# Second layer's attentions: all tanh sums on GpSimd, one 512-wide exponential per group, layer norms applied by GpSimd, two query banks

## The chip, the cores and the metric

The kernel runs on one core of a Trainium2 chip. The metric is the device time of one execution in microseconds (us), lower is better. The engines are named as in the profile: PE (TensorE matmul, with PEld its weight loads), DVE (VectorE), ACT (ScalarE), POOL (GpSimd) and SP (SyncE, which here only issues DMAs).

## The reference

A decoder of two layers on x of shape (64, 128, 128): 64 sequences of 128 rows of 128 numbers, after each sublayer a residual and a layer norm. Layer 0 is an attention, a cross attention and a butterfly network; layer 1 is an attention of 16 heads with 64 numbers each, a second cross attention of the additive kind, and a mixture of 8 experts. The change touches the two attentions of layer 1 alone. In short, per sequence x (128 x 128) with text terms of 77 tokens:

```
s_h  = x Wq_h (x Wk_h)^T / 8 + causal mask          16 heads
p_h  = exp(s_h - max) / sum
y    = norm(x + concat_h(p_h x Wv_h) Wo)
rho[s, t]  = w . tanh(W y[s] + txt[t]) + term[t]     77 tokens, 128 numbers each
q    = softmax over t of rho
g_k  = tanh(sum_t q[t] term_k[t] + b_k)              k = 0, 1
x'   = norm(y + y * g_0 + g_1)
```

The sum W y[s] + txt[t] for all s and t is 128 x 77 x 128 numbers per sequence, and so is the tanh.

## The kernel before, in words

`attentions_1` handles one sequence per round, 64 sequences in a software pipeline. Each engine has its own written-out program; `rounds` (L43) calls the engine's `body(i, u, on)` for rounds i = 0 to 64 + lag: 12 rounds are written out, 52 are a loop of four rounds per turn, the last ones are written out again. `on(k)` says whether the sequence i - k exists. A body runs through four slots c = 0 to 3, one for each group of four heads. The order within an engine is the order of the code, and engines wait for each other by semaphores only.

A group of four heads goes through these steps, each on a 128 x 512 tile: PE makes the turned queries into the bank `pP` (L1342), DVE copies them to `tT` (L1580), PE makes the scores into one of two banks `pS` (L1353, L1355), DVE takes the row maximum (L1601), ACT takes the exponential of one head at a time, with its sum, into `p` (L1474, four instructions and four reads of the accumulator), DVE inverts the sums (L1594), POOL multiplies (L1694), PE transposes (L1365), DVE or ACT copies (L1608, L1511), PE multiplies with the values (L1377). The bank `pP` also receives the values (L1347). The output projection is L1435, the residual L1614, the layer norm L105, L115, L134, L138, L145.

The additive attention of a sequence follows six rounds behind. The 77 tokens are cut into five chunks (16, 16, 16, 16, 13). The sums are made by DVE for chunks 0 and 3 (L1567) and by POOL for chunks 1, 2 and 4 (L1681) into buffers `args`; ACT takes the tanh into buffers `th` (L1483); PE reduces with the weight w (L1392) into the bank `pR`. DVE copies that out (L1587), PE turns it (L1416), DVE adds the term and takes the maximum (L1657, L1660), ACT the exponential, DVE the weighted sums (L1641, L1643), ACT the gates (L1550), DVE z and z2 (L1627, L1631) and the second norm.

SP loads each sequence, the text terms of each sequence, and last (L60, `load_ahead`) the weights of the experts that the next sublayer uses; its program ends only when these have landed, and the next sublayer begins when all five engines have ended.

Of the kernel before, what the change touches and what calls it, by code (L numbers as in the profile page):

```python
# [13 lines left out]
S = 128  # L14
# [1152 lines left out]
def attentions_1(nc, sem, n, x_all, ident, A, weights, ahead, context):  # L1167

    HQ = 4
    SCALE = float(DQ) ** -0.5
    BEHIND = 4
# [3 lines left out]
    ON_POOL = (1, 2, 4)  # L1188
    NB = T2P // 4
    R = NB // 4  # L1190
    PEEL_1 = 12
    with ExitStack() as ctx:
# [26 lines left out]
        pS = [bank(f"s_pS{k}") for k in range(2)]  # L1219

# [6 lines left out]
        s_s, s_nm, s_ex, s_rd, s_pn, s_tp, s_mix = (sem(f"s_{k}") for k in (  # L1227
            "scores", "negmax", "exp", "rden", "probs", "probsT_in_psum", "mixed"))
        s_pT = [sem(f"s_probsT{k}") for k in range(2)]
        s_yT, s_op, s_y = sem("s_yT_ready"), sem("s_out_in_psum"), sem("s_y_ready")  # L1230


        wz = sb("t_wz", [D, 63])
        rows, rowsT, feat = pair("t_xs", [S, D]), pair("t_xT", [D, S]), pair("t_feat", [D, S])
        txt = [sb(f"t_txt{k}", [D, T2P]) for k in range(4)]
        terms = [sb(f"t_terms{k}", [S, 3, T2P]) for k in range(4)]
        args = [sb(f"t_args{k}", [D, TC, S]) for k in range(4)]
        th = [sb(f"t_th{k}", [D, TC, S]) for k in range(3)]
# [4 lines left out]
        z, z2 = pair("t_z", [S, 1, D]), pair("t_z2", [S, 1, D])  # L1243
        norm_c = norm_parts(sb, sem, "t")
        pR = bank("t_pR")
        pN = bank("t_pN")

        c_set, c_zero = sem("t_set"), sem("t_zeroed")
        c_x, c_t = ([sem(f"t_{m}{k}") for k in range(2)] for m in ("loaded", "terms_loaded"))
        c_xp, c_xT, c_fg = (sem(f"t_{k}") for k in ("xT_in_psum", "xT", "proj_in_psum"))  # L1250
        c_feat = sem("t_feat_ready")
        c_sumd, c_sump = sem("t_sums_vector"), sem("t_sums_gpsimd")
        c_th, c_red = sem("t_tanh"), sem("t_reduced")
        c_rs, c_rt, c_rho, c_mx, c_ex = (sem(f"t_{k}") for k in ("rho_copied", "rho_turned", "rho_ready", "negmax", "exp"))
# [8 lines left out]


        BUFFER = {0: (0, 5), 3: (1, 5), 1: (2, 2), 2: (3, 5), 4: (2, 3)}

        def sums_ready(eng, t, k):

            if k in ON_POOL:
                eng.wait_ge(c_sump, 3 * t + ON_POOL.index(k) + 1)  # L1270
            else:
                eng.wait_ge(c_sumd, 2 * t + k // 3 + 1)

        def terms_loaded(eng, t, par):
            eng.wait_ge(c_t[par], landed(t, par) * 2)

        def buffer_free(eng, t, k):

            if awaited(NCH * t + k - BUFFER[k][1] + 1):
                eng.wait_ge(c_th, NCH * t + k - BUFFER[k][1] + 1)  # L1280

# [3 lines left out]
        def _(sp):  # L1285
            sp.wait_ge(c_zero, 5)

            def body(i, u, on):
                par = u % 2
                q = 1 - par  # L1290
                if on(0):
                    if awaited(i - 1):
                        sp.wait_ge(s_xp, i - 1)
                    sp.dma_start(xs[par][:], x_all[:, bass.ds(i, 1), :].rearrange("s b d -> s (b d)")).then_inc(s_x[par], 16)
                if on(BEHIND):
                    t = i - BEHIND
                    if not isinstance(t, int):
                        for value in (t - 1, t + 1):
                            sp.to_reg(value)
                    sp.wait_ge(norm["normed"], t + 1)  # L1300
                    if awaited(t - 1):
                        sp.wait_ge(c_xp, t - 1)
                    sp.dma_start(rows[par][:], x_all[:, bass.ds(t, 1), :].rearrange("s b d -> s (b d)")).then_inc(c_x[par], 16)
                if on(BEHIND + 1):
                    t = i - BEHIND - 1
                    in_registers(sp, 2 * (t - 3), 3 * (t - 3))
                    if awaited(2 * (t - 3)):
                        sp.wait_ge(c_acc, 2 * (t - 3))
                    if awaited(3 * (t - 3)):
                        sp.wait_ge(c_sump, 3 * (t - 3))  # L1310
                    if awaited(2 * (t - 3)):
                        sp.wait_ge(c_sumd, 2 * (t - 3))
                    sp.dma_start(txt[(u + 3) % 4][:, 0:T2], txt_all[:, bass.ds(t, 1), :].rearrange("d b t -> d (b t)")).then_inc(c_t[q], 16)
                    sp.dma_start(terms[(u + 3) % 4][:, :, 0:T2], row_all[bass.ds(t, 1), :, :].broadcast_to([S, 3, T2])).then_inc(c_t[q], 16)
            rounds(sp, n, BEHIND + 1, body, PEEL_1)
# [3 lines left out]
        def _(pe):  # L1319
# [11 lines left out]
            def turn_queries(a, q, c):  # L1331
                if c == 0:
                    pe.wait_ge(s_xT, a + 1)

                if c in (0, 3):
                    if awaited(4 * a + c):
                        pe.wait_ge(s_tT, 4 * a + c)
                else:
                    if awaited(2 * a + c):
# [884 lines left out]
```

## Time and profile before

| what | value |
|---|---|
| median of 3 runs | 3646.58 us (3645.49 to 3646.68) |
| the profiled execution's own time | 3650.66 us |
| its span in the trace | 3648.9 us |
| first transposition of `attentions_1` (L1458) | at 1377.0 us |
| start of the next sublayer | at 3086.0 us |
| busy in 1800 to 2800 us | DVE 92 to 93%, PE 90 to 91%, ACT 73%, POOL 60% |

The span is the time from the first to the last instruction in the trace; 1.8 us lie around it. The sublayer of the change is 1709 us of it. Its busy shares are read from a table of stretches: each engine's busy time in it divided by its length. A high share says only that the engine had work, not that others waited for it.

### The profile page before, as it was taken

What the parts mean: (1) busy time and instruction counts of PE and PEld (TensorE: products, weight loads), DVE (VectorE), ACT (ScalarE), POOL (GpSimd) and SP (SyncE); (2) the same over time, 40 slices, a digit from 0 to 9 for tenths busy, and PEclk for the clock granted to TensorE, in tenths of its full rate; (3) what the DMA queues carried; (4) which work ended last, traced back from release to release, by engine and by line L of the source; (5) the groups of instructions that cost most, each with busy time, mean ns of one, the idle gap of its engine ahead of it and who ended that gap; (6) DMA issues with size and microseconds to landing.
All of it is one profiled execution on the core that took longest, in us unless ns stands there. A gap on an engine that the chain in (4) does not pass through costs nothing. (4 is left out here: it accounts for less than half of the span.)

```text
span 3648.9 us, 75780 instructions
## 1 busy us (share of the span) xinstructions
PE 3130.1 (86%) x21777; PEld 2121.6 (58%) x21777; DVE 2814.2 (77%) x5119; ACT 2163.2 (59%) x6152; POOL 2042.0 (56%) x1982
## 2 busy tenths in 40 slices
PE   6999999999786499999998989899999886399993
PEld 3555555555563368666666666666666653377772
DVE  5888888888677654899999999999999996234444
ACT  4666666666574235877777777777777774033331
POOL 4667667666335212865656565666665664375335
PEclk9999999999898799999999999999999995599996
DMA  1100000002114110000000000000000002033332
GB/s 48 47 4 4 5 4 5 4 5 80 66 39 147 62 45 10 14 11 14 11 12 10 13 10 13 10 13 10 13 10 13 10 11 54 23 108 95 84 86 70
DMA packets 167618, 118.08 MB, mean 32 GB/s; under 512 B 49483, under 2 KB 152459, under 8 KB 167179
## 3 DMA queue, kind: packets, MB, share of 16 engines
q1 hardware_dynamic: 149248, 92.70, 9.5%
q0 software_dynamic: 8192, 16.79, 1.5%
q10 hardware_dynamic: 9995, 6.54, 0.6%
q8 instruction: 66, 1.08, 0.1%
q14 instruction: 117, 0.96, 0.1%
HBM read 58.87 MB, written 36.14 MB: 26 GB/s over the span
## 5 line engine op out<-in xcount | busy, mean ns | idle before, releaser
L1483 ACT ACTIVATE t_th<-t_args 128x2048 f32<-128x2048 f32 (+1 forms) x320 | 593.2, 1856 | 303.6 <-DVE t_args L1567 289.3
L1681 POOL TENSOR_TENSOR t_args<-t_feat,t_txt 128x2048 f32<-128x2048 f32 (+1 forms) x192 | 659.9, 3438 | 15.0 <-ACT t_th L1483 15.0
L1567 DVE TENSOR_TENSOR t_args<-t_feat,t_txt 128x2048 f32<-128x2048 f32 x128 | 647.4, 5058 | 4.3 <-issue 1.1
L1694 POOL TENSOR_TENSOR s_pn<-s_p,s_rden 128x512 f32<-128x512 f32 x256 | 268.2, 1048 | 644.5 <-DVE s_rden L1594 644.5
L478 ACT ACTIVATE a_pe<-a_pS,a_nmx 128x128 f32<-128x128 f32 x1024 | 290.8, 366 | 284.5 <-DVE a_nmx L416 284.2
L1474 ACT ACTIVATE s_p<-s_pS,s_nm 128x128 f32<-128x128 f32 x1024 | 364.4, 380 | 28.4 <-DVE s_nm L1601 28.4
L1392 PE MATMUL t_pR<-t_th,t_wz 128*32 128x512 f32 (+1 forms) x2560 | 350.4, 623 | 30.4 <-ACT t_th L1483 29.0
L566 POOL TENSOR_TENSOR a_kr<-a_kT,a_hmask 64x1024 f32<-64x1024 f32 x128 | 277.8, 2170 | 123.0 <-ACT a_kT L506 118.0
L1342 PEld LDWEIGHTS s_pP_<-s_xT,s_wa 128*128 128x128 f32 x2048 | 256.6, 196 | 112.2 <-issue 108.6
L301 PE MATMUL a_pS<-a_kr,a_ql 128*128 128x512 f32 x512 | 272.1, 613 | 34.2 <-ACT a_pe L478 27.9
L1342 PE MATMUL s_pP_<-s_xT,s_wa 128*128 128x128 f32 x2048 | 285.5, 283 | 1.5 <-ACT s_v L1504 1.1
L1355 PEld LDWEIGHTS s_pS<-s_xT,s_tT 128*128 128x128 f32 x2048 | 268.9, 191 | 9.6
L1355 PE MATMUL s_pS<-s_xT,s_tT 128*128 128x128 f32 x2048 | 269.9, 275 | 0.0
L1347 PE MATMUL s_pP_<-s_wv,s_xT 128*128 128x512 f32 x256 | 149.4, 667 | 137.8 <-DVE s_tT L1580 137.8
L411 DVE COPY_PREDICATED a_pS<-a_beside,a_bs 128x512 f32<-128x512 uint32 x256 | 244.0, 953 | 24.6 <-issue 3.0
L305 PE MATMUL a_pU<-a_kr,a_qu 128*128 128x512 f32 x512 | 262.6, 594 | 0.0
L1580 DVE COPY s_tT<-s_pP_ 128x512 f32<-128x512 f32 x256 | 174.8, 683 | 67.7 <-PE s_pP_ L1342 65.2
L1474 ACT ACTIVATION_READ_ACCUMULATOR s_p<-s_pS,s_nm 128x1 f32 x1024 | 223.8, 219 | 0.0
L2080 DVE TENSOR_TENSOR e_h<-e_sg,e_pU 128x344 f32<-128x344 f32 x160 | 81.8, 511 | 166.3 <-PE e_pU L1911 159.8
L406 DVE COPY_PREDICATED a_pS<-a_above,a_pU 128x512 f32<-128x512 uint32 x256 | 177.5, 693 | 34.0 <-PE a_pU L305 32.3
L1961 ACT ACTIVATE e_sg<-e_pG 128x344 f32<-128x344 f32 x160 | 73.2, 457 | 218.7 <-PE e_pG L1907 218.6
L416 DVE TENSOR_REDUCE a_nmx<-a_pS 128x4 f32<-128x512 f32 x256 | 177.0, 692 | 23.5
(281 smaller groups left out, 7269.9 us busy)
## 6 DMA issues: line engine op xcount, KB each, us to landing
e_rows_in<-a_blank SPq DMA_DIRECT2D x20, 512.0 KB, 5.3
e_xb<-e_rows_in SPq DMA_DIRECT2D x40, 256.0 KB
e_rows_out<-e_yb SPq DMA_DIRECT2D x40, 256.0 KB, 2.4
t_terms<-t_row_all SPq DMA_DIRECT2D x64, 115.5 KB, 3.8
b_wu<-in_L_ffn_up_weights SPq DMA_DIRECT2D x9, 512.0 KB, 4.4
b_wd<-in_L_ffn_down_weights SPq DMA_DIRECT2D x9, 512.0 KB, 6.0
a_xs<-x_all SPq DMA_DIRECT2D x64, 64.0 KB, 1.8
c_xs<-x_all SPq DMA_DIRECT2D x64, 64.0 KB
```

What stands on the lines that cost most here:

```text
L301: nc.tensor.matmul(pS[c % 2][:], ql[par][:, g, :], kr[par][:, c * 512:(c + 1) * 512], start=True, stop=True)
L305: nc.tensor.matmul(pU[:], qu[par][:, g, :], kr[par][:, c * 512:(c + 1) * 512], start=True, stop=True).then_inc(s_su, 1)
L478: last = nc.scalar.activation(pe_[c][:, j * S:(j + 1) * S], pS[c % 2][:, j * S:(j + 1) * S], ACT.Exp, bias=nmx[c][:, j:j + 1])
L566: nc.gpsimd.tensor_tensor(heads(kr[par][r, g * 1024:(g + 1) * 1024], 8), spread(kT[par][r, :], 8, 1), spread(hmask[r, :], S, 2), ALU.mult) ...
L1342: last = nc.tensor.matmul(pP[:, j * S:(j + 1) * S], wa[:, HQ * c + j, :], xT[q][:], start=True, stop=True)
L1355: last = nc.tensor.matmul(pS[c % 2][:, j * S:(j + 1) * S], tT[c % 2][:, j * S:(j + 1) * S], xT[par][:], start=False, stop=True, skip_group ...
L1392: last = nc.tensor.matmul(pR[32 * j:32 * j + 32, 0:w * S], wz[:, 31 - r:63 - r], th[TH[k]][:, b0:b0 + w, :].rearrange("p t f -> p (t f)"), ...
L1474: last = nc.scalar.activation(p[c][:, j * S:(j + 1) * S], pS[c % 2][:, j * S:(j + 1) * S], ACT.Exp, bias=nm[c % 2][:, j:j + 1], accum_out= ...
L1483: nc.scalar.activation(th[TH[k]][:, 0:nt, :], args[BUFFER[k][0]][:, 0:nt, :], ACT.Tanh).then_inc(c_th, 1)
L1567: nc.vector.tensor_tensor(args[BUFFER[k][0]][:, 0:nt, :], spread(feat[par][:], nt, 1), spread(txt[ring][:, t0:t0 + nt], S, 2), ALU.add).th ...
L1681: nc.gpsimd.tensor_tensor(args[BUFFER[k][0]][:, 0:nt, :], spread(feat[par][:], nt, 1), spread(txt[ring][:, t0:t0 + nt], S, 2), ALU.add).th ...
L1694: nc.gpsimd.tensor_tensor(heads(pn[cc % 2][:], HQ), heads(p[cc][:], HQ), spread(rden[cc][:], S, 2), ALU.mult).then_inc(s_pn, 1)
```

## The change

All five chunks of sums go to POOL, each into a buffer of its own, where the tanh is taken in place. The softmax of the 16 heads stays in the score bank: DVE takes the maximum and subtracts it in place, ACT takes one exponential over all four heads in place, DVE sums, inverts and multiplies into `pn`. POOL no longer multiplies the probabilities; it applies both layer norms (subtract, multiply), adds z2 and multiplies the weighted terms. ACT makes z and all copies of `pT`. There are two banks for queries, `pP[0]` for groups 0 to 2 and `pP[1]` for group 3 and the values; in return the rows of the additive attention, which had a bank `pN`, share the bank `pM` with four other users, and `middle_free` makes each wait until the one before has been read. POOL writes the normed rows to a tile of their own, PE reads them there, and SP writes them to `x_all` by DMA; SP does the same with the result, waits for the last of these, and then calls `load_ahead`.

```diff
-        pX, pO, pC = pM[:, 0:S], pM[:, 128:128 + D], pM[:, 256:256 + T2P]
-        pT_, pY, pP = (bank(f"s_p{k}_") for k in "TYP")
+        pX, pO, pC, pF = pM[:, 0:S], pM[:, 128:128 + D], pM[:, 256:256 + T2P], pM[:, 336:336 + S]
+        pT_, pY = bank("s_pT_"), bank("s_pY_")
+        pP = [bank(f"s_pP{k}") for k in range(2)]
...
+        READERS = ((c_rho, LAG_RHO), (s_xT, 0), (c_xT, LAG_ROWS), (s_y, LAG_Y), (c_feat, LAG_ROWS))
+
+        def middle_free(eng, i, use):
+
+            for k in range(1, len(READERS) + 1):
+                done, lag = READERS[use - k]
+                t = i - lag - (1 if use - k < 0 else 0)
+                if not isinstance(t, int) or 0 <= t < n:
+                    eng.wait_ge(done, t + 1)
+                    return
...
+                if on(LAG_Z):
+                    t = i - LAG_Z
+                    in_registers(sp, t + 1)
+                    sp.wait_ge(norm_c["normed"], t + 1)
+                    sp.dma_start(x_all[:, bass.ds(t, 1), :].rearrange("s b d -> s (b d)"), xo[q][:]).then_inc(c_out[q], 16)
+            rounds(sp, n, LAG_Z, body, PEEL_1)
+            for k in range(2):
+                sp.wait_ge(c_out[k], 16 * (n // 2))
             load_ahead(sp, s_ahead, ahead)
...
             def scores(x, par, c):
                 pe.wait_ge(s_tT, 4 * x + c + 1)
                 if awaited(4 * x + c - 1):
-                    pe.wait_ge(s_ex, 4 * x + c - 1)
+                    pe.wait_ge(s_pn, 4 * x + c - 1)
...
+                    if c == 2 and on(LAG_Y):
+                        t = i - LAG_Y
                         pe.wait_ge(s_yT, 2 * t + 2)
-                        if on(0):
-                            pe.wait_ge(s_xT, i + 1)
-                        if awaited(t):
-                            pe.wait_ge(s_y, t)
+                        middle_free(pe, i, 3)
                         for m in range(8):
                             last = nc.tensor.matmul(pO, yT[q][:, m, :], wo[:, m, :], start=(m == 0), stop=(m == 7))
...
+                    if c == 3 and on(LAG_ROWS):
+                        t = i - LAG_ROWS
+                        pe.wait_ge(c_xT, t + 1)
+                        middle_free(pe, i, 4)
+                        nc.tensor.matmul(pF, wf[:], rowsT[q][:], start=True, stop=True).then_inc(c_fg, 1)
...
             def exps(x, c):
-                act.wait_ge(s_nm, 4 * x + c + 1)
...
-                for j in range(HQ):
-                    last = nc.scalar.activation(p[c][:, j * S:(j + 1) * S], pS[c % 2][:, j * S:(j + 1) * S], ACT.Exp,
-                                                bias=nm[c % 2][:, j:j + 1], accum_out=den[c][:, j:j + 1])
-                last.then_inc(s_ex, 1)
+                act.wait_ge(s_sub, 4 * x + c + 1)
+                nc.scalar.activation(pS[c % 2][:], pS[c % 2][:], ACT.Exp).then_inc(s_ex, 1)
+
+            def tanh(t, k):
+                act.wait_ge(c_sum, NCH * t + k + 1)
+                nc.scalar.activation(args[k][:], args[k][:], ACT.Tanh).then_inc(c_th, 1)
...
+            def below_max(x, c):
+                s3 = heads(pS[c % 2][:], HQ)
+                dve.wait_ge(s_s, 4 * x + c + 1)
+                nc.vector.tensor_reduce(nm[c % 2][:], s3, AX, ALU.max).then_inc(s_nm, 1)
+                dve.wait_ge(s_nm, 4 * x + c + 1)
+                nc.vector.tensor_tensor(s3, s3, spread(nm[c % 2][:], S, 2), ALU.subtract).then_inc(s_sub, 1)
+
+            def normalise(x, c):
+                s3 = heads(pS[c % 2][:], HQ)
+                dve.wait_ge(s_ex, 4 * x + c + 1)
+                nc.vector.tensor_reduce(den[c % 2][:], s3, AX, ALU.add).then_inc(s_den, 1)
+                dve.wait_ge(s_den, 4 * x + c + 1)
+                nc.vector.reciprocal(rden[c % 2][:], den[c % 2][:]).then_inc(s_rd, 1)
+                dve.wait_ge(s_rd, 4 * x + c + 1)
+                if awaited(4 * x + c - 1):
+                    dve.wait_ge(s_tp, 4 * x + c - 1)
+                nc.vector.tensor_tensor(heads(pn[c % 2][:], HQ), s3, spread(rden[c % 2][:], S, 2), ALU.mult).then_inc(s_pn, 1)
...
+            def norm_put(parts, centred, t, par, out, y):
+
+                if awaited(t - 1):
+                    pool.wait_ge(parts["normed"], t - 1)
+                nc.gpsimd.tensor_tensor(centred[par][:], y, parts["mv"][par][:, 0, 0:1].broadcast_to([S, D]),
+                                        ALU.subtract).then_inc(parts["centred"], 1)
+                pool.wait_ge(parts["rstd_done"], t + 1)
+                pool.wait_ge(parts["centred"], t + 1)
+                nc.gpsimd.tensor_tensor(out[par][:], centred[par][:], parts["rstd"][par][:, 0:1].broadcast_to([S, D]),
+                                        ALU.mult).then_inc(parts["normed"], 1)
```

The order of the instructions on POOL in one round of the loop, before (two of the four slots; `t_args` are the sums, `s_pn` the normed probabilities):

```order
L1694 TENSOR_TENSOR s_pn<-s_p,s_rden 128x512
L40 ISA
L134 TENSOR_SCALAR s_vare<-s_mv 128x1
L138 TENSOR_TENSOR s_rstd<-s_vare,s_power 128x1
L1275 ISA
L1280 REGISTER_ALU
L1681 TENSOR_TENSOR t_args<-t_feat,t_txt 128x2048
L1691 REGISTER_ALU
L1693 REGISTER_ALU
L1694 TENSOR_TENSOR s_pn<-s_p,s_rden 128x512
```

And in the changed kernel, from the first norm's last step to the second norm (`t_xs` and `t_xo` are the normed rows, `t_z` is z2):

```order
L1646 TENSOR_TENSOR t_xs<-s_yc,s_rstd 128x128
...
L1635 TENSOR_TENSOR t_args<-t_feat,t_txt 128x2048
L1634 REGISTER_ALU
L1635 TENSOR_TENSOR t_args<-t_feat,t_txt 128x2048
...
L1668 TENSOR_TENSOR t_z<-t_z,x_all 128x128
L1675 TENSOR_TENSOR t_scr<-t_ex,t_terms 128x154
...
L1635 TENSOR_TENSOR t_args<-t_feat,t_txt 128x2048
L1634 REGISTER_ALU
L1635 TENSOR_TENSOR t_args<-t_feat,t_txt 128x2048
L134 TENSOR_SCALAR t_vare<-t_mv 128x1
L138 TENSOR_TENSOR t_rstd<-t_vare,t_power 128x1
```

POOL had a step of the softmax in each slot, and now has none; its wide sums went from three to five a round, with z2 and the weighted terms between them.

The order on PE in the changed kernel's third and fourth slot, where it uses the shared bank `s_pM` three times (rows turned, output projection, projection of the rows):

```order
L1402 MATMUL s_pM<-ident,t_xs 128x128
L1350 MATMUL s_pT_<-ident,s_pn 128x128 x4
L1417 ISA
L1420 MATMUL s_pM<-s_wo,s_yT 128x128 x8
...
L1341 MATMUL s_pS<-s_xT,s_tT 128x128 x4
...
L1350 MATMUL s_pT_<-ident,s_pn 128x128 x4
...
L1362 MATMUL s_pY_<-s_pT,s_v 64x128 x4
...
L1428 MATMUL s_pM<-t_xT,t_w 128x128
```

And the same two uses by the rows before, in a bank of their own (`t_pN`), in the second slot of the round:

```order
L1422 REGISTER_ALU
L1423 MATMUL t_pN<-t_xT,t_w 128x128
L1360 REGISTER_ALU
L1365 MATMUL s_pT_<-ident,s_pn 128x128 x4
L1377 MATMUL s_pY_<-s_pT,s_v 64x128 x4
```

The projection of the rows moved from the second slot to the end of the fourth, and it and the output projection now each follow another user of the same bank.

The end of SP's program for this sublayer, before (`e_wg`, `e_wu` and the three small ones are the experts' weights, L1192 leaves the sublayer):

```order
L1303 DMA t_xs<-x_all 128x128
L1313 DMA t_txt<-t_txt_all 128x77
L1314 DMA t_terms<-t_row_all 128x3x77
L1313 DMA t_txt<-t_txt_all 128x77
L1314 DMA t_terms<-t_row_all 128x3x77
L60 DMA e_wr<-in_L_ffn_Ws 128x8
...
L60 DMA e_wg<-in_L_ffn_Wg 128x8x344
L60 DMA e_wu<-in_L_ffn_Wu 128x8x344
L1192 UNCONDITIONAL_BRANCH
```

And in the changed kernel:

```order
L1283 DMA t_terms<-t_row_all 128x3x77
L1293 DMA x_all<-t_xo 128x128 x5
L60 DMA e_wr<-in_L_ffn_Ws 128x8
...
L60 DMA e_wg<-in_L_ffn_Wg 128x8x344
L60 DMA e_wu<-in_L_ffn_Wu 128x8x344
L1179 UNCONDITIONAL_BRANCH
```

The experts' weights stood behind the last load of the terms; now they stand behind the last five stores of the result.

## Rows read from the trace of the kernel before

**Rows 1.** Stretches: length, busy us of PE, PEld, DVE, ACT, POOL, clock, DMA, GB/s.

```profile
2359.00:2385.00 26.00, 23.01 (x188) 16.19 (x188) 25.01 (x34) 19.24 (x53) 15.82 (x11) 1.00 0.06 11
...
1499.00:1521.40 22.40, 22.40 (x192) 16.01 (x188) 17.48 (x30) 18.54 (x49) 18.59 (x10) 1.00 0.08 15
```

**Rows 2.** Timeline (start, us, engine, line): residual of sequences 0, 4, 5, 61.

```profile
1424.62 0.28 DVE L1614 TENSOR_TENSOR s_y<-s_pM,x_all 128x128 f32<-128x128 f32 x1
...
1498.95 0.28 DVE L1614 TENSOR_TENSOR s_y<-s_pM,x_all 128x128 f32<-128x128 f32 x1
...
1521.36 0.28 DVE L1614 TENSOR_TENSOR s_y<-s_pM,x_all 128x128 f32<-128x128 f32 x1
...
2981.85 0.28 DVE L1614 TENSOR_TENSOR s_y<-s_pM,x_all 128x128 f32<-128x128 f32 x1
```

**Rows 3.** Waits, 2200 to 2720 us (20 rounds): total, times, longest.

```profile
ACT t_th L1483 <- DVE t_args L1567: 98.1, 41, 3.7
PE s_pP_ L1347 <- DVE s_tT L1580: 50.1, 33, 2.2
```

**Rows 4.** Timelines: sums on POOL and DVE, and DVE's product beside a sum.

```profile
2213.62 3.68 POOL L1681 TENSOR_TENSOR t_args<-t_feat,t_txt 128x2048 f32<-128x2048 f32 x1
...
2213.82 3.58 DVE L1643 CUSTOM_DVE_ANT_0 t_scr<-t_ex,t_terms 128x77 f32<-128x77 f32 x1
...
2219.41 2.97 POOL L1681 TENSOR_TENSOR t_args<-t_feat,t_txt 128x1664 f32<-128x1664 f32 x1
...
2219.46 5.07 DVE L1567 TENSOR_TENSOR t_args<-t_feat,t_txt 128x2048 f32<-128x2048 f32 x1
```

**Rows 5.** Timelines: DVE's step with one input in PSUM while POOL sums.

```profile
1474.70 2.96 POOL L1681 TENSOR_TENSOR t_args<-t_feat,t_txt 128x1664 f32<-128x1664 f32 x1
...
1476.53 0.28 DVE L1614 TENSOR_TENSOR s_y<-s_pM,x_all 128x128 f32<-128x128 f32 x1
```

**Rows 6.** Groups, 1500 to 2900 us: shapes, count, busy us, mean ns.

```profile
L1681 POOL TENSOR_TENSOR t_args<-t_feat,t_txt 128x2048 f32<-128x2048 f32 x108 | 391.7, 3627 | 0.0
...
L1601 DVE TENSOR_REDUCE s_nm<-s_pS 128x4 f32<-128x512 f32 x215 | 142.0, 660 | 7.2 <-PE s_pS L1355 7.2
...
L1580 DVE COPY s_tT<-s_pP_ 128x512 f32<-128x512 f32 x215 | 146.6, 682 | 19.0 <-PE s_pP_ L1342 16.8 <-PE s_pS L1355 2.1
...
L1483 ACT ACTIVATE t_th<-t_args 128x2048 f32<-128x2048 f32 x215 | 413.2, 1922 | 253.3 <-DVE t_args L1567 253.3
...
L1498 ACT COPY s_yT<-s_pY_ 128x512 f32<-128x512 f32 x108 | 65.1, 603 | 0.0
```

**Rows 7.** POOL's timeline: a layer norm's root, then a sum.

```profile
2203.82 0.22 POOL L134 TENSOR_SCALAR s_vare<-s_mv 128x1 f32<-128x1 f32 x1
...
2204.66 3.61 POOL L1681 TENSOR_TENSOR t_args<-t_feat,t_txt 128x2048 f32<-128x2048 f32 x1
```

**Rows 8.** Groups, 300 to 1100 us: POOL's products in the first layer.

```profile
L600 POOL TENSOR_TENSOR a_pr<-a_ql,a_kT 64x127 f32<-64x127 f32 x90 | 40.1, 445 | 71.4 <-DVE a_ql L450 67.8
...
L566 POOL TENSOR_TENSOR a_kr<-a_kT,a_hmask 64x1024 f32<-64x1024 f32 x89 | 195.6, 2198 | 75.9 <-ACT a_kT L506 72.3
```

**Rows 9.** PE's timeline, fourth slot: scores, probabilities turned, values mixed.

```profile
2222.43 1.05 PE L1355 MATMUL s_pS<-s_xT,s_tT 128*128 128x128 f32 x8
...
2223.32 0.60 PE L1365 MATMUL s_pT_<-ident,s_pn 128*128 128x128 f32 x4
...
2223.85 0.66 PE L1377 MATMUL s_pY_<-s_pT,s_v 128*64 128x128 f32 x8
```

**Rows 10.** DMA issues (KB, us to landing); timelines at the sublayer's end.

```profile
a_xs<-x_all SPq DMA_DIRECT2D x64, 64.0 KB, 1.8
...
3031.24 0.48 SPq L60 DMA_DIRECT2D e_wr<-in_L_ffn_Ws  x1
...
3084.58 0.34 DVE L145 TENSOR_SCALAR x_all<-t_z,t_mv,t_rstd 128x128 f32<-128x128 f32 x1 [1.06 <-POOL t_rstd L138]
```

**Rows 11.** Stretch in which the experts' weights finish landing, columns as in 1.

```profile
3042.00:3045.00 3.00, 2.58 (x16) 0.56 (x10) 1.30 (x3) 1.78 (x1) 3.00 (x1) 0.71 0.55 189
```

More of the change, by code:

```diff
@@ L1402, in body @@
                         turn_queries(i - 1, q, c)
+                    if c == 0 and on(LAG_RHO):
+                        t = i - LAG_RHO
+                        pe.wait_ge(c_rs, t + 1)
+                        middle_free(pe, i, 0)
+                        for k in range(4):
+                            last = nc.tensor.matmul(pC[:, k * NB:(k + 1) * NB], rho_s[:, k, :], picked, start=True, stop=True)
+                        last.then_inc(c_rt, 1)
                     lag, cc = back(c, 1)
@@ L1553, in body @@
-                    if on(BEHIND + 2):
-                        tanh(i - BEHIND - 2, par, c if c < 3 else 4)
-            rounds(act, n, BEHIND + 4, body, PEEL_1)
+                    if c == 3 and on(LAG_ROWS):
+                        t = i - LAG_ROWS
+                        act.wait_ge(c_fg, t + 1)
+                        if awaited(NCH * (t - 1)):
+                            act.wait_ge(c_sum, NCH * (t - 1))
+                        nc.scalar.copy(feat[q][:], pF).then_inc(c_feat, 1)
+                    if c == 3 and on(LAG_SUMS):
+                        tanh(i - LAG_SUMS, 2)
@@ L1557, in _ @@
+            rounds(act, n, LAG_Z, body, PEEL_1)
         @block.vector
@@ L1702, in _ @@
-            rounds(pool, n, BEHIND + 5, body, PEEL_1)
+                if on(LAG_NORM):
+                    t = i - LAG_NORM
+                    norm_root(nc, pool, norm, t, par)
+                    if awaited(t - 1):
+                        pool.wait_ge(c_xp, t - 1)
+                    if awaited(t - 1):
+                        pool.wait_ge(c_kept[par], landed(t - 2, par))
+                    norm_put(norm, yc, t, par, rows, y[par][:, 0, :])
+                if on(LAG_SUMS):
+                    sums(i - LAG_SUMS, par, (u + 2) % 4, 0)
+                    sums(i - LAG_SUMS, par, (u + 2) % 4, 1)
@@ new lines, in body @@
+                if on(LAG_Z):
+                    t = i - LAG_Z
+                    pool.wait_ge(c_z, t + 1)
+                    if awaited(t - 1):
+                        pool.wait_ge(norm_c["normed"], t - 1)
+                    nc.gpsimd.tensor_tensor(z2[q][:, 0, :], z[q][:], x_all[:, bass.ds(t, 1), :].rearrange("s b d -> s (b d)"),
+                                            ALU.add).then_inc(c_z2, 1)
+                if on(LAG_RHO):
+                    t = i - LAG_RHO
+                    pool.wait_ge(c_ex, t + 1)
+                    if awaited(t - 1):
+                        pool.wait_ge(c_acc, t - 1)
+                    nc.gpsimd.tensor_tensor(scr[par][:], spread(ex[par][:], 2, 1), terms[u][:, 1:3, 0:T2], ALU.mult).then_inc(c_mul, 1)
@@ new lines, in body @@
+                if on(LAG_SUMS):
+                    sums(i - LAG_SUMS, par, (u + 2) % 4, 2)
+                    sums(i - LAG_SUMS, par, (u + 2) % 4, 3)
+                if on(LAG_Z):
+                    t = i - LAG_Z
+                    norm_root(nc, pool, norm_c, t, q)
+                    if awaited(t - 1):
+                        pool.wait_ge(c_out[q], landed(t - 2, q))
+                    norm_put(norm_c, zc, t, q, xo, z2[q][:, 0, :])
+                if on(LAG_SUMS):
+                    sums(i - LAG_SUMS, par, (u + 2) % 4, 4)
@@ L1705, in experts_1_weights @@
+            rounds(pool, n, LAG_Z, body, PEEL_1)
 def experts_1_weights(sb, A):
```

419 lines of the change are left out of this document (164 added, 255 removed).

## The prediction

> **What bounds the kernel now.** I read the table of stretches first, to see which engine is full. In a loop round DVE is busy 25.01 of 26 us and PE 23.01 [rows 1]. Then the timeline, for the pace: sequence 5's residual starts at 1521.36 and sequence 61's at 2981.85, so 56 rounds take 1460.5 us, 26.08 each [rows 2]. Then the waits, for what PE and ACT stand for. Over 20 rounds PE waits 50.1 us for DVE's copy of the queries and ACT 98.1 us for DVE's sums [rows 3]. So DVE sets the pace, with the copy queued behind its sums.
>
> Why DVE is full stands in the order of time. POOL's sum starts at 2219.41 and takes 2.97. DVE's starts 0.05 later and takes 5.07, which is 2.92 of waiting and 2.15 of work. A product of 77 columns beside a POOL sum takes 3.58 [rows 4]. Two such DVE sums a round are some 10.4 us for 4.3 of work. The opposite case decides the change's worth: DVE's residual, one input in PSUM and one in SBUF, runs in its usual 0.28 in the middle of a POOL sum [rows 5].
>
> What PE needs without waits is read where DVE is not yet in its way: between the residuals of sequences 4 and 5 a round takes 22.41 us with PE busy all 22.40 at clock 1.00, and 192 matmuls against 188 in a loop round [rows 1, 2]. PE's floor is 22.4. At most 26.08 - 22.4 = 3.7 us a round, 206 us, can come out of the steady rounds.
>
> **The change, per round.**
>
> DVE loses both sums, four copies to ACT and POOL, both norm applications, z, z2 and the narrow products. It gains per group a subtraction, a sum and a multiplication, each 128 x 512. The nearest rows are the reduction of that tile, 0.66, and the copy out of PSUM, 0.68 [rows 6]. The new steps have at most one SBUF input, so I give them 0.68 and no wait [rows 5]. Per group: copy 0.68, maximum 0.66, subtraction 0.68, sum 0.66, inverse 0.16, product 0.68, together 3.5; four groups 14.1; the other steps, none longer than 0.7, are 3. DVE has 17.1 us of work.
>
> ACT trades 16 small exponentials and their reads for four of 128 x 512, which I price like its copy of that size, 0.60, and takes two copies more. Five tanh are 4 x 1.92 plus 1.6, exponentials 2.4, eight copies 4.8, the rest 3: 19.5 us against 19.24 [rows 1, 6]. That the exponential writes PSUM has no row; at 0.3 or 1.0 us each ACT would still be at 18.3 to 21.1, below PE.
>
> POOL has five sums, 4 x 3.63 plus 2.97 = 17.5 [rows 4, 6]; two roots from 2203.82 to 2204.66, 0.84 each [rows 7]; and six products of 128 to 154 columns, which lie between the 0.445 of 127 columns on 64 partitions and the mean 2.2 of the wide one [rows 8]. I take 0.45, the nearest in width. In all 17.5 + 1.7 + 2.7 = 21.9 us. POOL fits under 22.4 only just, and it must also find its inputs ready.
>
> PE's matmuls stay the same, 22.4, but two new waits enter by the shared bank. Fourth slot: the projection of the rows waits for the residual. From the end of the scores DVE needs 0.2 to start, then 0.66, 0.68 and 0.28, 1.9 with gaps; PE has only the turning and mixing in between, 0.53 and 0.58 by their distances [rows 6, 9]. That is 0.85, with the copy of the reduced terms before it 1.0. Third slot: the output projection waits for ACT's copy of the turned rows, which stands behind a tanh of 1.92. Laid out slot by slot, ACT enters the third slot 0.6 after PE, has a copy and the tanh first (0.5 and 1.8 from start to start) and then the copy of the rows, 0.25: ready 3.15 after PE's slot began. PE gets there after queries 0.95, scores 1.1 and two turnings 0.7, at 2.75. That is 0.4; with ACT one copy later it is 1.0; it can also be 0. I take 0.6. Behind both waits stand the mixing and the reductions, all of which the pace counts. So the round is 22.4 + 1.0 + 0.6 = 24.0 us, bounded by 22.4 (no wait) and 26.1 (POOL, below). The old wait for the copy of the queries goes: between two copies DVE now has 3 us of softmax, 5 in the slot with the residual, and PE's slot is 5.6. POOL starts its round about 1 us late, after the second layer norm's statistics, and then waits some 2 us at z2 for ACT's z; 21.9 + 2 is again 24, so nothing is late beyond PE.
>
> Steady part: 56 x (26.08 - 24.0) = -116.5 us.
>
> The start. Without sums the pace was set by PE. Now it is the turn through the two score banks, since scores wait for the product of two groups before: scores 1.3, maximum, subtraction, sum, inverse and product 2.84, gaps 0.3, together 4.4 a group, 17.7 a round and 18.6 with the residual's steps. From sequence 0 to 5 the rounds took 96.7 us [rows 2]; now 2 x 18.6 + 22 + 2 x 24 = 107, +10. The three rounds before add 5. Start: +15.
>
> The end. From sequence 61's residual to the next sublayer it was 3086.0 - 2981.85 = 104.2 us, because the sums were shared between two engines [rows 2]. Now POOL alone has five more rounds: 2 to begin, 3 x 21.9 and 2 x 20.2 (no first norm) = 108. Then thirteen short steps from the last tanh to the last norm, 12. Then SP. The store of the last result, 1.8 to land [rows 10] with 0.3 to start. Only then are the experts' weights issued. Their first issue was at 3031.24 and their last bytes landed halfway through the stretch 3042 to 3045, at 3043.5: 12.3 us [rows 10, 11]. They were hidden by 41 us of rounds; now nothing hides them. Leaving costs 1.1. In all 108 + 12 + 2.1 + 12.3 + 1.1 = 135.5, +31. If the weights' landing were hidden by something after all, it would be +19; if the start of the chain were slower, +40.
>
> Sum: -116.5 + 15 + 31 = -70.5 us. The profiled execution took 3650.66 (span 3648.9), so 3580.2; the median of the runs is 4.1 lower, 3646.58, which makes 3576.
>
> One rule of the Trainium skill speaks against the change. The page "GPSIMD Engine Reference", section "3.1 Elementwise — side-by-side cycle accounting", gives 4497 ns for a sum of 2048 fp32 columns on GpSimd. By that five sums would be an estimated 21.6 us and POOL's round 26, no faster than now. This trace has 108 such sums with a mean of 3.63, so the measurement decides.
>
> **The rivals.**
>
> POOL becomes the bound, and the kernel is slower. Place: the five sums and two norms in one program on POOL. Price: POOL's product of 1024 columns in the first layer averages 2.198, while the sums of 1664 and 2048 columns (2.97 and 3.61, 1.67 ns a column) would put it at 1.9, 16% less [rows 4, 7, 8]. Sums 16% longer, and the narrow products 0.2 longer, make 17.5 x 1.16 + 1.7 + 3.9 = 25.9, and with the late start 26.5: 56 x 0.4 + 46 = +68, 3715. It decides from 26.08 - 46 / 56 = 25.26 us a round on. For it: POOL's waits between its steps are only guessed, and it has 2 us of slack. Against it: DVE no longer holds POOL up. The Trainium skill's figure above would lead to the same place.
>
> The shared bank costs nothing, as ACT and DVE run ahead. Round 22.6, the end and start as above: -195 + 46 = -149, 3498. For it: DVE has 7 us of slack. Against it: the residual follows the scores of its own slot, which no slack shortens.
>
> The change doesn't do what it says: DVE's eight wide steps on PSUM are held by POOL's sums after all. Each meets a sum seven times in ten and waits half of it, 1.8: 10 us more on DVE, 27 to 28 us a round, over 3750. Rows 5 speak against it, and DVE's reductions beside sums keep their mean of 0.66 [rows 6].
>
> **Chances.** The forecast, a round of 23.4 to 24.9 us, 0.60 (3543 to 3627). No cost of the bank 0.14. POOL or another engine between 25 and 25.26 us a round 0.06. POOL the bound 0.17. DVE held by POOL 0.03. What a measurement can tell from no change is 0.2%, 7 us. Faster by more than that 0.74, within it 0.06, slower 0.20. The range leaves out the lowest and the highest tenth: 3500 to 3670; the likeliest case's own is 3543 to 3627.
>
> **What would show it.** The residual's distance in the loop at 24.0 (under 23 or over 25 and the step on the two waits is wrong). PE's largest waits before the projection of the rows, for the residual, and before the output projection, for ACT's copy. DVE's subtraction and product at 0.68 with no tail beside sums. POOL busy 90% with sums at 3.6, and its narrow products at 0.45. The three stretches: start +15, end +31, with the experts' weights issued after the last store and all engines idle for some 12 us. If the loop's round stays at 26 or more, the prediction is wrong.

## The result, and the profile after

The changed kernel takes 3693.52 us (median, 3690.05 to 3694.27) against 3646.63 for the kernel before in the same session: a ratio of 1.0125, 95% interval 1.0107 to 1.0142. It is 1.3% slower, where I had forecast 3576 and a range up to 3670. The profiled execution has a span of 3692.2 us against 3648.9, so 43.3 us are to be found.

The pace is read from the residual again, as in [rows 2]. Its timeline in the kernel after (start us, duration us, engine, line):

```profile
1529.30 0.28 DVE L1596 TENSOR_TENSOR s_y<-s_pM,x_all 128x128 f32<-128x128 f32 x1
...
1838.85 0.28 DVE L1596 TENSOR_TENSOR s_y<-s_pM,x_all 128x128 f32<-128x128 f32 x1
...
1863.12 0.28 DVE L1596 TENSOR_TENSOR s_y<-s_pM,x_all 128x128 f32<-128x128 f32 x1
...
2994.58 0.28 DVE L1596 TENSOR_TENSOR s_y<-s_pM,x_all 128x128 f32<-128x128 f32 x1
```

From sequence 5 to 61 the 56 rounds take 1465.3 us, 4.8 more than before. But they are not alike. 43 of them take 24.27 or 24.28 us, as the two rows in the middle show, and the last 24.11. The other 12 take 32.9 to 33.9. They are exactly four rounds apart, and the loop's body is four rounds: each turn back to the top of the loop makes the next round some 8.8 us longer, 105.9 us in all. Without these the steady part is 1465.3 - 105.9 = 1359.4 against 1460.5 before, that is -101.1 us.

What happens in the long round stands in TensorE's timeline, at one of the turns:

```profile
1810.81 1.64 PE L1323 MATMUL s_pP<-s_xT,s_wa 128*128 128x128 f32 x6 [3.00 <-issue]
1813.97 0.79 PE L1323 MATMUL s_pP<-s_xT,s_wa 128*128 128x128 f32 x2 [1.52 <-issue]
1814.55 1.73 PE L1393 MATMUL s_pM<-ident,t_rho_s 128*128 128x20 f32 x8
```

and in the stretches around it, columns as in [rows 1]:

```profile
1810.00:1812.00 2.00, 1.19 (x5) 1.20 (x6) 0.00 (x0) 1.94 (x2) 2.00 (x2) 0.56 0.40 73
1812.00:1816.00 4.00, 2.48 (x13) 2.19 (x12) 0.69 (x1) 0.00 (x0) 1.71 (x1) 0.50 0.01 1
1816.00:1820.00 4.00, 4.00 (x13) 2.46 (x12) 1.51 (x3) 0.00 (x0) 0.00 (x0) 0.50 0.00 0
1820.00:1824.00 4.00, 4.00 (x35) 2.00 (x35) 1.72 (x5) 2.28 (x4) 2.57 (x1) 0.94 0.02 4
```

L1323 is the first matmul of the body. TensorE stands 3.00 us before it and 1.52 us after six of its eight products, and what it waits for is "issue": no semaphore and no data that the profile shows. From within the first standstill on the granted clock is 0.50, the lower of the two levels (1.2 GHz): by the shares of the first and the last stretch from about 1810.3 to 1820.5. In it the eight matmuls of a group's scores take 1.91 us (at 1816.51), where they take 1.05 afterwards (at 1824.49). TensorE works 8.2 us of that time and loses half of them, 4.1. With the 4.5 us of standing these are 8.6, and this round is 32.92 - 24.28 = 8.6 us too long.

The waits of TensorE over all 56 rounds (1529.30 to 2994.58 us: total, times, longest) put it first:

```profile
PE s_pP L1323 <- issue: 60.6, 24, 3.3
PE s_pM L1428 <- DVE s_y L1596: 48.3, 56, 0.9
PE s_pM L1420 <- ACT t_xT L1488: 18.0, 56, 0.3
```

The second and third are the two shared-bank waits of the forecast, 0.86 and 0.32 us each. The wait for the copy of the queries of [rows 3] is gone. In [rows 1] the long stretch had DVE at 25.01 of 26 us; now DVE has 16.10 of 24 (columns as in [rows 1]):

```profile
1840.00:1864.00 24.00, 22.82 (x192) 15.95 (x188) 16.10 (x33) 16.54 (x26) 20.97 (x16) 1.00 0.07 14
```

And the groups (1500 to 2900 us), which answer to [rows 6]:

```profile
L1635 POOL TENSOR_TENSOR t_args<-t_feat,t_txt 128x2048 f32<-128x2048 f32 x213 | 764.7, 3608 | 94.8 <-PE t_pR L1377 94.8
...
L1547 DVE TENSOR_TENSOR s_pS<-s_pS,s_nm 128x512 f32<-128x512 f32 x213 | 149.0, 699 | 7.3
...
L1545 DVE TENSOR_REDUCE s_nm<-s_pS 128x4 f32<-128x512 f32 x213 | 146.8, 689 | 125.4 <-PE s_pS L1341 125.4
L1445 ACT ACTIVATE s_pS<-s_pS 128x512 f32<-128x512 f32 x213 | 124.6, 585 | 249.8 <-DVE s_pS L1547 249.1
...
L1668 POOL TENSOR_TENSOR t_z<-t_z,x_all 128x128 f32<-128x128 f32 x52 | 23.8, 458 | 146.9 <-ACT t_z L1513 146.9
L1642 POOL TENSOR_TENSOR s_yc<-s_y,s_mv 128x128 f32<-128x128 f32 x53 | 21.1, 399 | 0.0
```

The clue to the standstill is a line on DMA queues that I had passed over. Queue, kind, packets, MB, share; first the kernel before:

```profile
q8 instruction: 66, 1.08, 0.1%
```

then the kernel after:

```profile
q8 instruction: 174, 2.85, 0.3%
```

A packet of q8 is 16 KB. By the packets' times the trace before has none between 1695 and 2968 us, that is in the loop; the trace after has nine in each turn of 105.9 us, to the end of the loop. The trace before records 49,100 instructions of TensorE (weight loads, products and the sequencer's own; an fp32 product is four). 32,204 of them repeat a turn of a loop, so the program has 16,896, and 66 packets x 256 = 16,896. So a packet is 256 instructions of TensorE, the kernel before fetches each block once, and the kernel after fetches its loop again at each turn. Why it is nine packets a turn, where the body lies in eight blocks, no run shows.

The end, in SyncE's timeline and its stretch:

```profile
3117.01 0.33 SPq L60 DMA_DIRECT2D e_wr<-in_L_ffn_Ws  x1
...
3131.02 0.34 SPq L1810 DMA_DIRECT2D e_hide<-in_hide  x1
```

```profile
3117.30:3131.00 13.70, 0.00 (x0) 0.00 (x0) 0.00 (x0) 0.00 (x0) 0.00 (x0) 0.50 0.61 207
```

No engine works while the experts' weights land. From sequence 61's residual to the next sublayer it is 136.4 us, +32.2. The start is +7.9: sequence 5's residual stands at 1529.30 against 1521.36 [rows 2]. 7.9 - 101.1 + 105.9 + 32.2 = 44.9. The next sublayer itself is 1.7 us shorter (561.2 against 562.9), which leaves the 43.3 of the spans.

### The profile page after: what moved, and what is told of

Same layout as the page of the kernel before. It is cut to its first block and busy times, and to the rows that moved or that the text cites. A ratio compares the mean times of both kernels' runs of the same rounds, so it can differ in the third digit from the quotient of the medians.

```text
span 3692.2 us, 73337 instructions
## 1 busy us (share of the span) xinstructions
PE 3149.8 (85%) x21777; PEld 2128.6 (58%) x21777; DVE 2329.8 (63%) x5183; ACT 2027.6 (55%) x4552; POOL 2372.2 (64%) x2238
## 5 line engine op out<-in xcount | busy, mean ns | idle before, releaser
L1635 POOL TENSOR_TENSOR t_args<-t_feat,t_txt 128x2048 f32<-128x2048 f32 (+1 forms) x320 | 1108.6, 3480 | 95.9 <-PE t_pR L1377 95.9
L1449 ACT ACTIVATE t_args<-t_args 128x2048 f32<-128x2048 f32 (+1 forms) x320 | 595.2, 1860 | 37.6 <-POOL t_args L1635 37.6
L1569 DVE COPY s_tT<-s_pP 128x512 f32<-128x512 f32 x256 | 177.0, 692 | 414.7 <-PE s_pP L1323 413.9
L1323 PEld LDWEIGHTS s_pP<-s_xT,s_wa 128*128 128x128 f32 x2048 | 259.8, 198 | 225.5 <-issue 224.2
L1323 PE MATMUL s_pP<-s_xT,s_wa 128*128 128x128 f32 x2048 | 312.8, 297 | 61.0 <-issue 60.6
L1377 PE MATMUL t_pR<-t_args,t_wz 128*32 128x512 f32 (+1 forms) x2560 | 340.8, 607 | 25.2 <-ACT t_args L1449 15.2
L1445 ACT ACTIVATE s_pS<-s_pS 128x512 f32<-128x512 f32 x256 | 149.7, 585 | 302.4 <-DVE s_pS L1547 301.5
L1545 DVE TENSOR_REDUCE s_nm<-s_pS 128x4 f32<-128x512 f32 x256 | 176.5, 689 | 150.0 <-PE s_pS L1341 150.0
L2092 POOL DMA_INDIRECT e_rows_in<-x_all,e_slot x128 | 124.0, 969 | 102.8 <-DVE e_slot L2011 64.1
L1521 ACT COPY s_pT<-s_pT_ 128x512 f32<-128x512 f32 x256 | 149.9, 586 | 73.1 <-PE s_pT_ L1350 73.1
```

Of the source, the lines that this page charges most:

```text
L1323: last = nc.tensor.matmul(pP[c // 3][:, j * S:(j + 1) * S], wa[:, HQ * c + j, :], xT[q][:], start=True, stop=True)
L1377: last = nc.tensor.matmul(pR[32 * j:32 * j + 32, 0:w * S], wz[:, 31 - r:63 - r], args[k][:, b0:b0 + w, :].rearrange("p t f -> p (t f)"), s ...
L1449: nc.scalar.activation(args[k][:], args[k][:], ACT.Tanh).then_inc(c_th, 1)
L1635: nc.gpsimd.tensor_tensor(args[k][:], spread(feat[par][:], nt, 1), spread(txt[ring][:, t0:t0 + nt], S, 2), ALU.add).then_inc(c_sum, 1)
```

## The experiments

The runs were made in three sessions, in which the kernel before took 3648.5, 3646.4 and 3647.2 us (medians), so some 2 us between two runs say nothing. Each ratio is to the kernel before of its own session.

**1. Where the loop starts.** My theory was that the loop's body, some 1630 TensorE instructions, is held where it touches 7 blocks of 256 and not where it touches 8, and that this hangs on where in a block it begins. The change had moved the start by 52 instructions (50 by the trace's records). The edit adds products of one column, whose result is overwritten, ahead of the first round; each is four instructions:

```diff
+            for _k in range(8):
+                nc.tensor.matmul(pS[0][:, 0:1], wqk[:, 0, 0, :], wqk[:, 1, 0, 0:1], start=True, stop=True)
             for h in range(H):
```

> The kernel after, with 8 narrow products (32 TensorE instructions) added before its first round, so that the loop over the rounds starts 32 instructions further on. Theory A (instruction fetch: the loop body of some 1630 TensorE instructions is held on the chip where it touches 7 blocks of 256 instructions of the 16 KB fetches, and not where it touches 8; the kernel after starts about 241 instructions into a block and touches 8, and 32 more move its start to about 17 of the next block, 7 blocks): the 12 long rounds go, 12 x 8.8 = 106 us, to 3588 us (3578 to 3600), and the trace has about 66 fetches of 16 KB instead of 174. Theory B (the long rounds come from the turn of the loop itself, a queue or a wait that recurs every 4 rounds): nothing changes, 3693 within 5 us. Theory C (GpSimd's or the clock's doing): nothing changes either.

Measured: 3591.88 us, ratio to before 0.9845 (0.9829 to 0.9861), 66 fetches. Every round from sequence 5 to 60 takes 24.28 us. 32 instructions of no use make the kernel 101.6 us faster. Theories B and C are out. The stretches of the 56 rounds, e1 and then after, show where the 105.9 us were:

```profile
1532.79:2892.19 1359.40, 1293.16 (x10527) 898.39 (x10527) 913.02 (x1905) 941.70 (x1399) 1185.18 (x841) 1.00 0.08 15
1529.30:2994.58 1465.28, 1338.39 (x10527) 931.35 (x10527) 912.91 (x1906) 943.00 (x1399) 1184.83 (x841) 0.96 0.08 15
```

The same 10,527 matmuls keep TensorE busy 45.2 us longer in after, at the lower clock. With the 60.6 us of standing, which e1 doesn't have, these are 105.8.

> The kernel after with 48 narrow products (192 TensorE instructions) before its first round. Theory A: the loop starts at about 241 + 192 - 256 = 177 of a block, 177 + 1628 = 1805 instructions, over 7 x 256 = 1792, so it still touches 8 blocks: the 12 long rounds stay, 3693 us within 8 us, about 174 fetches. Theory B and C: no change, as for 32. A theory in which any added instruction helps (a start that is later or warmer): about 3590 as well.

Measured: 3607.66 us, ratio 0.9892 (0.9875 to 0.9908), 66 fetches. This expectation failed: no long rounds. The 15.8 us above e1 are the 40 further products: the residual of sequence 0 is at 1445.11 instead of 1429.34. (In the timelines 48 of them take 20.6 us and 8 take 3.5.) Either the theory was wrong or the offset from which I counted, an estimate read off the place of the second standstill.

> The kernel before with 192 TensorE instructions added before its first round. Theory A: its loop starts at about 37 of a block and touches 7; with 192 more it starts at 229, 229 + 1636 = 1865, and touches 8: 12 or 13 long rounds appear, each some 8 to 9 us, 3647 + 100 to 115 = 3745 to 3765 us, and some 170 fetches of 16 KB where there were 66. Theory B and C: within 5 us of 3647.

Measured: 3717.32 us, ratio 1.0193 (1.0176 to 1.021), 174 fetches. The kernel before can be given the same illness, though the time is under the expected 3745 to 3765. In the profiled execution (3708.95, the fastest of the four) 17.7 us are the products and 40.8 the loop, whose first round of each turn takes 28.8 to 31.4 us. That is only 3.4 us a turn. Over the 56 rounds TensorE stands 35.6 us for "issue" and is busy 16.1 us longer, but it waits 10.9 us less for VectorE (125.8 instead of 136.7), and these make the 40.8: it makes up part of the delay in the 2.4 us a round that it waited anyway.

> The kernel before with 32 TensorE instructions added before its first round: the loop starts at 69 of a block, 69 + 1636 = 1705, still 7 blocks. Theory A: no change beyond the added products themselves, 3647 to 3651 us, 66 fetches. If any padding slowed the kernel before, it would show here too.

Measured: 3653.11 us, ratio 1.001 (1.0001 to 1.002), 66 fetches; the residual of sequence 0 is 2.5 us later. That is 2 us over the expected range, with no change but the products.

> The kernel after with 208 TensorE instructions before its first round, 16 more than the 192 which were fast. With the offset corrected by the first runs (the kernel after starts 226 into a block, the 192-instruction pad 162, 162 + 1628 = 1790, just inside 7 x 256 = 1792): here 226 + 208 - 256 = 178, 178 + 1628 = 1806, 8 blocks. Theory A (blocks touched): the 12 long rounds are back, 3693 + 21 us for the 52 narrow products = 3705 to 3722, and some 174 fetches. Rival (any shift away from the kernel after is fast, or a start as late as this one): 3609.

Measured: 3687.92 us, ratio 1.0114 (1.0097 to 1.0131), 174 fetches. The long rounds are back (30.1 to 31.7 us), though the time is under the expected 3705 to 3722, because a turn costs less here than in after. Four products more than in e2, under 2 us of work, cost 80.3. A theory in which any shift helps is out. TensorE's wait for "issue" over the 56 rounds, 24 times in after, comes 12 times here:

```profile
PE s_pP L1325 <- issue: 35.8, 12, 3.1
```

So e5 stands once a turn, 2.8 to 3.2 us, and after twice, 4.5 to 5.9 us together. The busy time is 43.8 us above e1's, nearly the 45.2 of after. That makes 79.6 us for the twelve turns instead of 105.9, and the difference is the second standstill. The compiled start of the loop, with one constant for what stands ahead of the program, fits all seven. The constant was set after the first four runs: e1 and e2 allow only 32 to 36 for it, and here it is 34. So e5 alone tested it. The traces' own records bear out the bodies and the pads exactly, and the distance between the two kernels' starts to within 2:

```
kernel             start in block   + body   = end   blocks   fetches   us
e1, after +32             2           1628    1630      7        66     3591.9
before                   22           1636    1658      7        66     3646.6
e4, before +32           54           1636    1690      7        66     3653.1
e2, after +192          162           1628    1790      7        66     3607.7
e5, after +208          178           1628    1806      8       174     3687.9
e3, before +192         214           1636    1850      8       174     3717.3
after                   226           1628    1854      8       174     3693.5
```

7 x 256 is 1792, and the border lies between 1790 and 1806.

The Trainium skill, page "Runtime: NRT & Kernel Launch", section "Instruction fetch mechanics", says that instructions are fetched in blocks of 16 KiB, 256 instructions, which the 66 packets agree with, and that TensorE has room for 128 KiB, which would be eight blocks; here a body over seven is held and one over eight is not. The section also says that a taken branch to outside a window of two pages stalls. By that all of these kernels would stall at each turn; e1 and the kernel before, with a body of more than six blocks, do not, and the measurement decides.

**2. What the parts of the change are worth**, each with a pad that keeps the loop within 7 blocks, so against e1's 3591.9.

> The kernel after with the pad, but the sums of chunks 0 and 3 on VectorE as before (1, 2 and 4 on GpSimd). Theory A (VectorE's two 5 us sums per round were what the kernel before waited for, by holding up the query copies and the softmax): VectorE has 16.3 + 10 = 26.3 us of work per round of 24.3, so it becomes the bound: the round is 26.3 to 28 us, 56 x 2 to 3.7 = 115 to 210 us more, 3705 to 3800; the drain gets shorter, minus 20. Rival B (GpSimd at 21.2 of 24.3 us is the bound of the round now): the round gets shorter than 24.28 and the time falls below 3592.

The edit makes VectorE issue the sums of chunks 0 and 3 again, with a semaphore of its own. Measured: 3729.76 us (3719.59 to 3748.43), ratio 1.0243 (1.0215 to 1.0272); the usual round is 26.47 us, and theory A's range holds. With two sums back on VectorE the changed kernel is 138 us slower, so taking them off is what the steady gain rests on. The wait has another place than in the kernel before: in 968 us TensorE waits 69.7 us, in 36 times, for VectorE's product of the softmax, and not for the copy of the queries.

> The kernel after with the pad, but all queries and values go through one PSUM bank again, with the waits of the kernel before (the second query bank stays unused). Theory A (TensorE's waits for the copy out of the one bank are what the second bank took away): the trace of before has 100.6 us of these waits in 63 over 1060 us, 2.5 us per round; not all comes back, since VectorE no longer has the sums, whose 5 us held the copies up: 0.5 to 1.5 us per round, 30 to 85 us more, 3620 to 3680. Rival B (with the sums off VectorE the copy is always in time): under 10 us, 3592 to 3602.

```diff
-                    last = nc.tensor.matmul(pP[c // 3][:, j * S:(j + 1) * S], ...
+                    last = nc.tensor.matmul(pP[1][:, j * S:(j + 1) * S], ...
```

The values, the copy and the waits follow, as in the kernel before.

Measured: 3593.46 us, ratio 0.9851 (0.9834 to 0.9867), the round 24.28 to the hundredth. The second query bank is worth nothing once the sums are off VectorE; rival B was right.

> The kernel after with the 32-instruction pad (3592), but the exponential of a group as four of 128 columns instead of one of 512; softmax stays in PSUM and VectorE keeps subtraction and sums. ScalarE has 4 x some 370 instead of 585 ns, 3.6 us more per round, 20.4 of 24.3 us. Theory A (TensorE bounds the round, ScalarE has slack): under 8 us, 3590 to 3600. Rival B (the softmax chain through ScalarE and VectorE sets the round): 0.9 us for each of the chain's groups, up to 3.6 us per round, 3640 to 3790.

Measured: 3600.75 us, ratio 0.9874 (0.9858 to 0.9891): 8.9 more, just over theory A's bound. The round is 24.46. In 968 us TensorE's wait for the copied rows (the output projection's) is 19.5 us in 39 times, 0.50 each, instead of 0.32: this is the whole 0.18. ScalarE has slack, but not in front of that copy.

**3. The shared bank.** The bank that e7 left idle goes to the output projection. The pad is 40 instructions here and in e12:

```diff
-        pX, pO, pC, pF = pM[:, 0:S], pM[:, 128:128 + D], ...
+        pX, pC, pF = pM[:, 0:S], ...
+        pO = pP[0][:, 0:D]
-                        middle_free(pe, i, 3)
+                        if awaited(t):
+                            pe.wait_ge(s_y, t)
```

> The kernel after with a pad of 40 instructions, queries and values through one bank (which alone cost 1.6 us), and the bank so freed given to the output projection, so that it no longer takes turns with the text feature's products. In the kernel with the pad TensorE waits 34.5 us in 40 rounds for the residual before the feature projection and 12.9 for the copied rows before the output projection: 0.86 + 0.32 per round. Theory A (the round is TensorE's work and these two waits, the prediction's sum): both go, the round falls from 24.28 to 23.1 us, 60 x 1.18 = 70 us less less what appears elsewhere: 3525 to 3545. Rival B (something else, GpSimd at 21.2 us with its chain through ScalarE, sets the 24.28): over 3580.

Measured: 3513.28 us, ratio 0.9635 (0.9619 to 0.9651), better than expected. The round is 22.82, TensorE has no wait left, and in the table of stretches it is busy all the time:

```profile
1800.00:2600.00 800.00, 800.00 (x6594) 561.99 (x6594) 568.79 (x1191) 589.54 (x877) 742.43 (x528) 1.00 0.08 16
```

So TensorE's own work is 22.82 a round. The edit took away 24.28 - 22.82 = 1.46: the 1.18 of the two wait rows and 0.28 of busy time (1293.16 us in e1's 56 rounds are 23.09 each). POOL, busy 93%, still isn't the bound.

**4. The end.**

> The kernel after with the 32-instruction pad (3591.9 us), and the experts' weights requested from SyncE's program four rounds after the last round's load instead of after the last output store. The stage then ends with the last store and not with the weights. Theory (the prediction's end term): the last norm ends at 3114.7 in the trace of after and the next sublayer starts at 3131.0, 16.3 us later, of which a store and the leave need some 3 to 4: 12 to 13 us less, 3579 to 3581. Rival: the weights' transfer, now beside the drain, holds up the row stores and the loads of the drain, and the gain is under 5 us.

```diff
+                if isinstance(i, int) and i == n + LAG_ROWS:
+                    for dst, src in ahead:
+                        sp.dma_start(dst, src).then_inc(s_ahead, 16)
             rounds(sp, n, LAG_Z, body, PEEL_1)
             for k in range(2):
                 sp.wait_ge(c_out[k], 16 * (n // 2))
-            load_ahead(sp, s_ahead, ahead)
+            sp.wait_ge(s_ahead, 16 * len(ahead))
```

Measured: 3578.13 us, ratio 0.9807 (0.9791 to 0.9823), 13.8 less than e1. The next sublayer starts 3.6 us after the last norm's start (3014.05 to 3017.63), against 16.3.

> The kernel after with the pad and the early weights, and for the last 5 tiles (59 to 63) the sums of chunks 1 and 3 on VectorE. In the drain GpSimd is busy 19.55 of 20 us for some 110 us and VectorE 3 of 20. Theory (the drain is bound by the sums on GpSimd): 5 tiles x 7.2 us = 36 us leave GpSimd; the drain is then held by the tanh and TensorE at its lower clock, so 20 to 33 us less than the kernel with early weights alone: 3547 to 3560. Rival: the drain is a chain through all engines and hardly shortens, under 8 us.

Measured: 3566.15 us, ratio 0.978 (0.9764 to 0.9796), 12.0 less than e6. Both expectations missed it. POOL did set the drain, but the two engines do not sum at the same time. The timeline of this run, POOL and DVE:

```profile
2934.78 0.57 POOL L138 TENSOR_TENSOR s_rstd<-s_vare,s_power 128x1 f32<-128x1 f32 x1
2935.09 2.29 DVE L1605 TENSOR_TENSOR t_args<-t_feat,t_txt 128x2048 f32<-128x2048 f32 x1 [2.87 <-PE t_pR L1405]
2935.32 2.31 POOL L1681 TENSOR_TENSOR s_yc<-s_y,s_mv 128x128 f32<-128x128 f32 x1
...
2937.71 2.28 DVE L1605 TENSOR_TENSOR t_args<-t_feat,t_txt 128x2048 f32<-128x2048 f32 x1
2937.78 2.47 POOL L1685 TENSOR_TENSOR t_xs<-s_yc,s_rstd 128x128 f32<-128x128 f32 x1
2940.22 3.60 POOL L1674 TENSOR_TENSOR t_args<-t_feat,t_txt 128x2048 f32<-128x2048 f32 x1
```

POOL's subtraction and product, 0.40 us elsewhere, take 2.31 and 2.47, until DVE's sum is over. A sum moved from POOL (3.61) to DVE (2.29) saves only their difference, 1.3, and two in each of five tiles 13. That is what was found: from the first of POOL's steps z in the drain to the fifth after it, 98.0 us in e1 (2903.54 to 3001.52) became 84.6 (2904.30 to 2988.94).

> The output projection's bank, the early weights and the drain's sums on both engines together, with the pad of 40. If the parts add up: e11 less 13.8 for the weights less 12.0 for the drain, 3500 to 3520. If GpSimd, now nearer to the bound, takes back a part: up to 3545.

Measured: 3491.5 us (3484.67 to 3492.9), ratio 0.9571 (0.9555 to 0.9587), below the expected 3500 to 3520 and the fastest of all: 156 us under before and 202 under after. The gains of the end add up (13.8 + 12.0 expected, 21.8 measured against e11) to within 4 us.

## Why the prediction was wrong

- **The failed step** is "Steady part: 56 x (26.08 - 24.0) = -116.5 us". The 24.0 is a round built of the engines' work and their waits for one another, and I multiplied it by all 56 rounds. What a turn of the loop costs TensorE in fetched instructions had no term: 105.9 us. The prediction says that TensorE's matmuls stay the same and takes its instructions for work only; that they also have a place, from which it depends whether the loop is held, it does not weigh. e1 takes that cost away with nothing else and lands at 3591.9; without it the forecast would have been 16 us off, 0.4%. Part of that closeness is luck: the round was forecast too short by 15 us in all and the start too long by 7.
- **The round**: 24.28 instead of 24.0. The floor was 22.82 and not 22.4. The stretch of [rows 1] from which I read it holds the same 188 matmuls as a round of the loop (the four more are at its edges), but the distances from start to start differ: in e11 the queries take 3.98 us a round instead of 3.78 and the projection of the rows 0.42 instead of 0.22. Why is open. The two waits were 0.86 and 0.32 instead of 1.0 and 0.6, in the two places named.
- **VectorE and ScalarE**: its steps on PSUM at 0.69 and 0.70 instead of 0.66 and 0.68, with no tail beside sums; exponential 0.585 instead of 0.60. The prices were right, but the sum for ACT was not: 16.8 us a round instead of 19.5 (DVE 16.3 instead of 17.1). ACT bounded nothing in either case. The price that the Trainium skill, page "GPSIMD Engine Reference", section "3.1 Elementwise — side-by-side cycle accounting", gives for a sum on GpSimd, 4497 ns, is not borne out: 213 sums have a mean of 3608 ns.
- **POOL**: products 0.40 to 0.51 instead of 0.45, the whole 21.2 us a round instead of 21.9, and it waits for ScalarE's z 2.6 to 2.9 us a round. Right.
- **Start** +7.9 instead of +15: the three rounds before sequence 0's residual cost 1.2 and not 5, and the five after it 103.4 and not 107. **End** +32.2 instead of +31, with all engines idle for 13.7 us. Right.
- **The rivals.** 3693 lies near the 3715 of "POOL becomes the bound", but that mechanism is not what happened: sums are not longer, and POOL's own new wait (94.8 us for TensorE, before its sums) is at the turns. Who reads the time alone would pick the wrong cause. "The shared bank costs nothing" came true only in e11, which took the bank's sharing away: 3513 where the rival had 3498.
- **What had spoken for it in the profile of before**: the count of q8, 66, with none in the loop. It shows that the loop is held, and that this is a thing that can be lost. How near it was to the border, the profile does not show; that needed the count of the compiled instructions and the runs.
- **A term that the pace hid**: over its 56 rounds the kernel before had a granted clock of 0.97, and e1 1.00. TensorE was busy 1321.6 us before and 1293.2 in e1. So of the 101.1 us of the steady part 73 are waits and 28 are busy time. How much of the 28 the clock gave, against the longer distances named above, was not tried apart.

What stays open: which 32 to 36 instructions stand ahead of the program, and why TensorE stands twice a turn in after and once in e5, at another place in the block. Standing and low clock add up to the whole loss in both, but they were not tried apart.

## What to carry to other kernels

Where a loop's body has as many TensorE instructions as here (some 1630), look at the instruction queue's packets and for long rounds exactly one loop body apart; a wait "issue" on the first matmul of the body is the mark. A few instructions ahead of the loop can be worth more than the whole change, in either direction, so compare two versions of such a kernel only when both hold their loops. And what is moved behind the last store of a stage, such as a load for the next one, is paid for: here 13.8 us.

## What the runs showed of the hardware

- TensorE's loop body was held over 7 blocks of 256 instructions and fetched anew (9 packets a turn) over 8; a turn then cost 3.4 us on average where the engine had waits in which to make it up, and 5.8 to 9.6 where it had few.
- Of the 105.9 us lost at twelve turns 60.6 were the standing itself. At the turn shown, with 3.00 and 1.52 us of it, the granted clock was 0.50 for 10.2 us, of which TensorE worked 8.2.
- A VectorE sum of 128x2048 with both inputs in SBUF takes 2.29 us alone, and GpSimd's step of 0.40 us beside it 2.31 to 2.47: they take turns in both directions, as the 5.07 of [rows 4] had shown in one. VectorE's subtraction with one side in PSUM did not (0.70 us at most in 224, beside sums of 3.6).
- A product of one column costs TensorE 0.43 us in fp32 at a granted clock of 0.50 (48 in 20.6 us in e2).
